# First setup work moved off VectorE, fewer constant products, and a new order of the ends, in an attention and slot layer

## What was changed

- W_v's last column is negated and added by ScalarE (`values_setup`), instead of subtracted by VectorE; W_shell's is subtracted by GpSimd (`shell_setup`). The bias copies stay on VectorE (`biases_setup`).
- W_outT, omegaT, the two value biases and the two shell biases have signals of their own, and omegaT is issued ahead of the biases; `weights_setup` waits for each where it is needed, for the biases only in its second half.
- The first norm's four tiles are split, two on ScalarE and two on VectorE (`norm_setup`).
- Four constant products instead of six.
- On each engine the written-out steps ahead of the loop and behind it are in a new order. Only VectorE's first lines of it are shown.

```diff
+const const_chain ln_half wv_neg wv_shift wv_bias wsh_shift wsh_bias wv wo bv om wsh bsh w wf wi
...
+                if b == 0:
+                    e.wait_ge(s["ln_half"], 2)
...
-                for _ in range(6):
+                for _ in range(4):
...
             def weights_setup(c):
                 if c == 0:
                     e.wait_ge(s["const"], 1)
-                    e.wait_ge(s["wa"], 16 * 3)
-                    e.wait_ge(s["shifted"], SHIFTED)
+                    e.wait_ge(s["wo"], 16)
+                    e.wait_ge(s["wv_shift"], 2)
+                else:
+                    e.wait_ge(s["wv_bias"], 1)
+                    e.wait_ge(s["bv"], 16 * 2)
                 p, _ = G.take(s["wcast"], 2 * c + 4)
                 at["setup_mm", c] = p
                 cs = slice(c * 128, c * 128 + 128)
                 columns_of(p, 0, [(wv_n[:, z, cs], woT[:, z, :]) for z in range(2)] + [(last, boutr)][:c])
+                e.wait_ge(s["wsh_bias" if c else "wsh_shift"], 1)
                 columns_of(p, 256, [(wsc[:, cs], ident[0:65, 0:65])])
+                if c == 0:
+                    e.wait_ge(s["om"], 16)
                 columns_of(p, 322, [(wsc[0:64, cs], omT)]).then_inc(s["setup_mm"], 1)
...
-            load(woT, chunks(a["W_outT"]), "wa")
-            load(bvc, a["b_v"], "wv")
-            load(boutr, row(a["b_out"]), "wa")
-            load(omT, a["omegaT"], "wa")
+            load(woT, chunks(a["W_outT"]), "wo")
+            load(omT, a["omegaT"], "om")
+            load(bvc, a["b_v"], "bv")
+            load(boutr, row(a["b_out"]), "bv")
+
+            def values_setup():
+                e.wait_ge(s["wv"], 16)
+                e.activation(negated.unsqueeze(2), wv_n[:, :, D - 1:D], ACT.Copy, scale=-1.0).then_inc(s["wv_neg"], 1)
+                e.wait_ge(s["wv_neg"], 1)
+                for z in range(2):
+                    e.activation(wv_n[:, z, 0:D - 1], wv_n[:, z, 0:D - 1], ACT.Identity,
+                                 bias=negated[:, z:z + 1], scale=1.0).then_inc(s["wv_shift"], 1)
...
-                for t in range(4):
+                for t in range(4 if b else 2):
...
-            def values_setup():
-                e.wait_ge(s["wv"], 16 * 2)
-                for z in range(2):
-                    e.tensor_scalar(wv_n[:, z, 0:D - 1], wv_n[:, z, 0:D - 1], wv_n[:, z, D - 1:D], None,
-                                    ALU.subtract).then_inc(s["shifted"], 1)
-                e.wait_ge(s["shifted"], 2)
-                e.tensor_copy(wv_n[:, :, D - 1:D], bvc.unsqueeze(2)).then_inc(s["shifted"], 1)
-
-            def shell_setup():
-                e.wait_ge(s["wsh"], 16 * 4)
-                e.tensor_scalar(wsc[:, 0:D - 1], wsc[:, 0:D - 1], wsc[:, D - 1:D], None,
-                                ALU.subtract).then_inc(s["shifted"], 1)
-                e.wait_ge(s["shifted"], 4)
-                e.tensor_copy(wsc[:, D - 1:D], bsc).then_inc(s["shifted"], 1)
...
+            def biases_setup():
+                e.wait_ge(s["wv_shift"], 2)
+                e.wait_ge(s["bv"], 16 * 2)
+                e.tensor_copy(wv_n[:, :, D - 1:D], bvc.unsqueeze(2)).then_inc(s["wv_bias"], 1)
+                e.wait_ge(s["wsh_shift"], 1)
+                e.wait_ge(s["bsh"], 16 * 2)
+                e.tensor_copy(wsc[:, D - 1:D], bsc).then_inc(s["wsh_bias"], 1)
+
+            def norm_setup():
+                e.wait_ge(s["ln_b"], 1)
+                for t in (2, 3):
+                    e.tensor_scalar(xn[:, 0, t, 0:D - 1], X[:, 0, t, 0:D - 1], rs[:, 0, 1, t:t + 1],
+                                    rs[:, 0, 2, t:t + 1], ALU.mult, ALU.add).then_inc(s["ln_half"], 1)
...
-            clear_setup(); ln_stats(0, 0, 0); ln_stats(0, 0, 1); scale_a_setup(); values_setup()
-            shell_setup(); ln_stats(0, 1, 0); ln_stats(0, 1, 1); scale_b_setup(); weights_high()
-            weights_low(0); weights_low(1); xn_low(0, 0, 0); ln_stats(1, 0, 0); xn_low(0, 0, 1)
...
+            clear_setup(); ln_stats(0, 0, 0); ln_stats(0, 0, 1); scale_a_setup(); biases_setup()
+            ln_stats(0, 1, 0); ln_stats(0, 1, 1); norm_setup(); weights_high(); scale_b_setup()
+            weights_low(0); weights_low(1); ln_stats(1, 0, 0); xn_low(0, 0, 0); xn_low(0, 0, 1)
...
+            def shell_setup():
+                e.wait_ge(s["wsh"], 16 * 2)
+                e.tensor_scalar(wsc[:, 0:D - 1], wsc[:, 0:D - 1], wsc[:, D - 1:D], None,
+                                ALU.subtract).then_inc(s["wsh_shift"], 1)
...
-                load(bsc[0:64, :], column(a["b_shell"]), "wsh")
-                load(bsc[64:65, :], row(a["b_charge"]), "wsh")
+                load(bsc[0:64, :], column(a["b_shell"]), "bsh")
+                load(bsc[64:65, :], row(a["b_charge"]), "bsh")
...
```

More of the change, by code:

```diff
@@ L184, in build @@
         bvc = stg[:, 0:2]
+        negated = stg[:, 4:6]
         boutr = stg[0:1, 8:8 + D]
@@ L717, in _ @@
[L717 to L726, removed]
@@ L727, in _ @@
-            proj(4, 0, 1); proj(4, 0, 2); logits(3, 0); xn_t(4, 1, 1); values(2, 7); proj(4, 0, 3)
-            proj(4, 1, 0); e_t(3, 0); proj(4, 1, 1); proj(4, 1, 2); xm_t(2, 0, 0); e_t(3, 1); proj(4, 1, 3)
-            slot_v(0); values(3, 0); xm_t(2, 0, 1); logits(3, 1); out_mm(0, 0); e_t(3, 2); hidden(2, 0)
+            proj(2, 0, 2); proj(2, 0, 3); logits(1, 0); xn_t(3, 0, 0); values(0, 7); proj(2, 1, 0); e_t(1, 0)
+            xn_t(3, 0, 1); e_t(1, 1); proj(2, 1, 1); proj(2, 1, 2); logits(1, 1); e_t(1, 2); xm_t(0, 0, 0)
@@ new lines, in _ @@
+            values(1, 0); values(1, 1); e_t(1, 3); proj(2, 1, 3); values(1, 2); e_t(1, 4); xm_t(0, 0, 1)
+            logits(1, 2); q_t(2); xm_t(0, 1, 0); values(1, 3); xm_t(0, 1, 1); e_t(1, 5); hidden(0, 0)
+            values(1, 4); hidden(0, 1); z_t(2); e_t(1, 6); xn_t(3, 1, 0); values(1, 5); route(0)
+            xn_t(3, 1, 1); values(1, 6); proj(3, 0, 0); rt_t(0); proj(3, 0, 1); phi(2); e_t(1, 7)
+            proj(3, 0, 2); proj(3, 0, 3); logits(2, 0); xn_t(4, 0, 0); values(1, 7); proj(3, 1, 0); e_t(2, 0)
@@ new lines, in _ @@
+            e_t(2, 1); proj(3, 1, 1); xm_t(1, 0, 0); logits(2, 1); xm_t(1, 0, 1); values(2, 0); proj(3, 1, 2)
+            proj(3, 1, 3); gather(0); e_t(2, 2); values(2, 1); hidden(1, 0); gi_t(0); e_t(2, 3); q_t(3)
+            values(2, 2); xm_t(1, 1, 0); values(2, 3); e_t(2, 4); gx_rz(0); xm_t(1, 1, 1); logits(2, 2)
+            e_t(2, 5); z_t(3); hidden(1, 1); xn_t(4, 0, 1); values(2, 4); values(2, 5); al_t(0); route(1)
+            gx_n(0); e_t(2, 6); proj(4, 0, 0); rt_t(1); values(2, 6); phi(3); e_t(2, 7); proj(4, 0, 1)
@@ L730, in _ @@
+            proj(4, 0, 2); xn_t(4, 1, 0); logits(3, 0); xn_t(4, 1, 1); values(2, 7); proj(4, 0, 3)
+            proj(4, 1, 0); proj(4, 1, 1); proj(4, 1, 2); e_t(3, 0); proj(4, 1, 3); xm_t(2, 0, 0); slot_v(0)
+            xm_t(2, 0, 1); e_t(3, 1); values(3, 0); out_mm(0, 0); logits(3, 1); e_t(3, 2); hidden(2, 0)
             gather(1); out_mm(0, 1); e_t(3, 3); values(3, 1); gi_t(1); values(3, 2); xm_t(2, 1, 0)
-            xm_t(2, 1, 1); e_t(3, 4); gx_rz(1); q_t(4); hidden(2, 1); z_t(4); logits(3, 2); route(2); gx_n(1)
@@ L732, in _ @@
-            rt_t(2); values(3, 3); e_t(3, 5); al_t(1); values(3, 4); values(3, 5); e_t(3, 6); e_t(3, 7)
-            slot_v(1); values(3, 6); values(3, 7); phi(4); gather(2); logits(4, 0); out_mm(1, 0); gi_t(2)
+            xm_t(2, 1, 1); q_t(4); gx_rz(1); e_t(3, 4); hidden(2, 1); z_t(4); logits(3, 2); route(2); gx_n(1)
+            rt_t(2); values(3, 3); e_t(3, 5); values(3, 4); values(3, 5); al_t(1); e_t(3, 6); e_t(3, 7)
+            slot_v(1); values(3, 6); values(3, 7); phi(4); gather(2); out_mm(1, 0); logits(4, 0); gi_t(2)
@@ L747, in _ @@
[L747 to L756, removed]
@@ new lines, in _ @@
+            xm_t(13, 0, 1); xm_t(13, 1, 0); proj(15, 1, 2); proj(15, 1, 3); values(14, 1); e_t(14, 3)
+            xm_t(13, 1, 1); hidden(13, 0); values(14, 2); hidden(13, 1); e_t(14, 4); values(14, 3); q_t(15)
+            logits(14, 2); route(13); z_t(15); e_t(14, 5); rt_t(13); al_t(12); values(14, 4); slot_v(12)
+            e_t(14, 6); values(14, 5); values(14, 6); e_t(14, 7); phi(15); gather(13); logits(15, 0)
+            out_mm(12, 0); gi_t(13); values(14, 7); e_t(15, 0); gx_rz(13); xm_t(14, 0, 0); values(15, 0)
@@ new lines, in _ @@
+            e_t(15, 1); gx_n(13); xm_t(14, 0, 1); logits(15, 1); out_mm(12, 1); e_t(15, 2); e_t(15, 3)
+            values(15, 1); xm_t(14, 1, 0); hidden(14, 0); xm_t(14, 1, 1); e_t(15, 4); values(15, 2)
+            hidden(14, 1); logits(15, 2); route(14); values(15, 3); rt_t(14); slot_v(13); values(15, 4)
+            e_t(15, 5); e_t(15, 6); e_t(15, 7); values(15, 5); al_t(13); values(15, 6); values(15, 7)
+            gather(14); out_mm(13, 0); gi_t(14); gx_rz(14); xm_t(15, 0, 0); xm_t(15, 0, 1); gx_n(14)
@@ L761, in _ @@
+            xm_t(15, 1, 0); xm_t(15, 1, 1); hidden(15, 0); hidden(15, 1); end_route(0); al_t(14); end_route(1)
```

(68 more changed lines are left out.)

239 lines of the change are left out of this document (86 added, 153 removed).

## What the kernel has to compute

```python
h = layernorm(x)
q = tanh(h @ W_charge.T + b_charge)[..., 0]
shell = h @ W_shell.T + b_shell
shell = shell / maximum(norm(shell), 1e-12)
proj = shell @ omega.T + rff_bias
phi_s = concatenate([cos(proj), sin(proj)]) * rff_scale
phi = (phi_c[..., :, None] * phi_s[..., None, :]).reshape(b, n, -1) @ W_combine.T
attn = softmax(where(causal, phi @ phi.T * T / temp, -inf))
x = x + (attn @ (h @ W_v.T + b_v)) @ W_out.T + b_out
# then on layernorm(x): top-8 routing to 64 slots, one GRU step of the slots,
# and the slot values gathered back to the tokens and added to x
```

## Baseline

| quantity | value |
|---|---|
| median of 3 runs | 689.54 us (689.33 to 690.92) |
| profiled execution | 689.16 us, its span 687.4 us |
| TensorE busy | 672.4 us, 98% |
| VectorE busy | 602.4 us, 88% |
| ScalarE busy | 514.5 us, 75% |
| GpSimd busy | 389.2 us, 57% |
| TensorE busy from 100 to 200 us | 96.52 us |
| TensorE busy from 200 to 560 us | 359.93 us |
| one 128x255 pass of the first norm on ScalarE | 599 ns (mean of 128) |

### One profiled run, no edit

How to read it: one execution, slowest core, us unless ns; L and a number is a source line. 1 busy time by engine, 2 the same in 40 slices (tenths; PEclk the granted TensorE clock), 3 DMA queues, 4 the chain that set the end, 5 groups by cost and what they waited for, 6 DMA issues and landing times.

```text
span 687.4 us, 15845 instructions
## 1 busy us (share of the span) xinstructions
PE 672.4 (98%) x4626; PEld 541.2 (79%) x4626; DVE 602.4 (88%) x1989; ACT 514.5 (75%) x1478; POOL 389.2 (57%) x830
## 2 busy tenths in 40 slices
PE   8999999999899999999999999999999999999996
PEld 4867878787697987879798787979878787978774
DVE  6788998797989898998989899898989989899975
ACT  3979889777596996959688695968879596885461
POOL 3727867362665647376565737556583756655310
PEclk9999999999999999999999999999999999999999
DMA  8343020204233050323215042421504232121004
GB/s 235 111 154 93 1 62 1 63 2 138 48 104 81 23 157 9 122 63 118 67 40 146 2 126 60 123 63 56 130 1 131 56 123 62 62 62 63 1 28 157
DMA packets 49115, 54.11 MB, mean 79 GB/s; under 512 B 6212, under 2 KB 40582, under 8 KB 49030
## 3 DMA queue, kind: packets, MB, share of 16 engines
q1 hardware_dynamic: 48260, 52.57, 27.7%
q10 hardware_dynamic: 770, 0.53, 0.3%
HBM read 20.58 MB, written 16.78 MB: 54 GB/s over the span
## 4 chain that ended last, share of the span: by engine, by line
PE 85%; DVE 3%; SPq 3%; POOL 2%; ACT 2%; issue 2%; DMA 1%; POOLq 0%; DVEq 0%; ACTq 0%
PE ps L321 17%; PE ps L349 16%; PE ps L443 15%; PE ps L476 6%; PE ps L546 6%; PE ps L415 6%; PE ps L641 4%; PE ps L531 4%; PE ps L488 2%; SPq L1704 2%; PE ps L392 2%; PE ps L398 2%; PE ps L617 2%; PE ps L395 2%; PE ps L308 1%
## 5 line engine op out<-in xcount | busy, mean ns | idle before, releaser
L241 POOL TENSOR_TENSOR Z<-Z,QB 128x512 f32<-128x512 f32 x60 | 77.4, 1289 | 81.1 <-ACT Z L834 79.3
L779 ACT ACTIVATE xn<-X,rs 128x255 f32<-128x255 f32 x128 | 66.4, 599 | 71.3 <-POOL rs L1549 71.3
L443 PE MATMUL ps<-Vh,Eh 128*128 128x256 f32 x320 | 88.7, 304 | 0.1
L349 PE MATMUL ps<-W1h,xh 128*128 128x354 f32 x256 | 88.7, 347 | 0.0
L349 PE MATMUL ps<-W1h,xl 128*128 128x354 f32 x256 | 83.3, 325 | 0.6 <-DVE xl L1039 0.5
L349 PE MATMUL ps<-W1l,xh 128*128 128x354 f32 x256 | 83.0, 324 | 0.0
L443 PE MATMUL ps<-Vl,Eh 128*128 128x256 f32 x320 | 80.8, 280 | 0.0
L845 ACT ACTIVATE E<-ps,nmax 128x128 f32<-128x128 f32 (+3 forms) x128 | 68.0, 537 | 9.3 <-DVE nmax L1095 9.0
L1046 DVE TENSOR_TENSOR Vl<-ps,Vh 128x256 fp32r<-128x256 f32 x128 | 53.5, 421 | 23.0 <-ACT Vh L804 20.6
L1103 DVE TENSOR_TENSOR El<-ps,Eh 128x128 fp32r<-128x128 f32 (+3 forms) x128 | 61.8, 483 | 12.4 <-ACT Eh L855 11.0
L268 POOL TENSOR_SCALAR xm<-X,rs 128x256 f32<-128x256 f32 x124 | 69.8, 576 | 2.4 <-POOL rs L1558 1.2
(11 more groups left out here) (245 smaller groups left out, 1960.0 us busy)
## 6 DMA issues: line engine op xcount, KB each, us to landing
X<-in_x SPq DMA_DIRECT2D x32, 512.0 KB, 4.5
xmT<-Z SPq DMA_DIRECT2D x120, 128.0 KB, 2.3
out_x<-X SPq DMA_DIRECT2D x30, 512.0 KB, 3.3
out_x<-X SPq DMA_DIRECT2D x4, 256.0 KB, 2.5
X<-in_gru_whhT SPq DMA_DIRECT2D x1, 768.0 KB
wih<-in_gru_wihT SPq DMA_DIRECT2D x1, 768.0 KB, 5.7
X<-in_W_v ACTq DMA_DIRECT2D x1, 256.0 KB, 4.4
X<-in_W_outT ACTq DMA_DIRECT2D x1, 256.0 KB
```

Of the source, the lines that this page charges most:

```text
L241: e.tensor_tensor(Z[:, i + 1, :], Z[:, i, :], QB[:, :], ALU.mult).then_inc(s["zm"], 1)
L349: ins = e.matmul(p[:, 0:FEATS], x[:, d, c, t * 128:t * 128 + 128], w[:, c, :], start=j == 0, stop=j == 5)
L443: ins = e.matmul(p[:, 0:D], w[:, r % 2, j * 128:j * 128 + 128], v[:, (2 * k + d) % 4, j, :], start=z == 0, stop=z == len(parts) - 1)
L779: ins = e.activation(xn[:, d, t, 0:D - 1], X[:, b % NX, t, 0:D - 1], ACT.Identity, bias=rs[:, d, 2, t:t + 1], scale=rs[:, d, 1, t:t + 1])
```

## On the chip

Change in run time: -0.48%.

The changed kernel takes 686.78 us (median of 6 runs, 686.13 to 687.58). The kernel before, run again on the same chips, takes 689.75 us (6 runs, 689.33 to 690.92). The ratio is 0.9952, with an interval of 0.9941 to 0.9964: by the ratio it is faster by 0.48%, by the two medians by 2.97 us (0.43%).

What follows compares the result with a forecast made beforehand. The prediction took TensorE, busy 98% of the span, to bound the kernel. From 689.54 us it took 0.4 us for the start and 0.6 us for the new order, giving 688.5 us, range 685.6 to 691.6.

Steps and rivals of the forecast that it cites:

- within 0.3%: Outcome case for the whole kernel: measured time within 0.3% of the kernel before, chance 0.48.
- faster by over 0.3%: Outcome case for the whole kernel: faster than the kernel before by over 0.3%, chance 0.32.
- 0.4 us from the start: Start of the kernel: about 0.4 us of the 1.0 us lead stays, from VectorE's backlog after the slot setup.
- 0.6 from the order: First three pairs and tail: the new order of work gains 0.6 us, uncertain by about 2 us either way.
- TensorE bounds the kernel: Whole kernel: TensorE is busy 98% of the span.
- the middle has nothing to win: Middle of the kernel: it has no idle time to win.
- only idle time can shrink: TensorE: only its idle time can shrink, at the start, the stretch up to about 200 us and the tail.
- The start's gain: Start: first real projections come some 1.0 us earlier, most given back as TensorE's slot setup waits behind tau's load.
- The constant products end at 7.1 us: Start, TensorE: without four of 12 passes, 0.70 us each, they end at about 7.1 us, later if early passes are longer.
- the first setup product starts at about 8.3: Start, TensorE: with subtractions moved to ScalarE and GpSimd, it can start at about 8.3 us instead of 9.69.
- The tail, idle 8.15 us: Tail: TensorE idle 8.15 of 48 us, named with the first three pairs as where the new order could gain.
- The way to the slower side: First three pairs or tail: new order holds back a buffer or result; tail idle grows 2.4 us, giving 691.9 us.

## Review

### Why the prediction was right on the total and wrong on the place

The main cause of the 2.97 us is the new order of the written-out steps between about 93 us and the loop, on all four engines at once. With that order alone, and the old setup, start and tail, the kernel took 686.56 us against 689.12 (0.9951, 0.9934 to 0.9967), a ratio that can't be told from that of the change (0.9952). That all four engines have to take part is shown only in so far as the one try with two of them lost time. In the trace TensorE's step that opens the loop, the feature map of pair 4, moved from 180.35 us to 177.42. Between the feature maps of pairs 1 and 4 the same products take 3.18 us less, 2.33 of it idle time of TensorE. Most of the waits that shrank lie between 160 and 180 us: 0.75 us for ScalarE's sine, 0.32 for its GELU, 0.41 and 1.53 for VectorE before; 0.31 for ScalarE, 0.21 and 0.80 for VectorE after. The sine's input leaves VectorE 3.72 us earlier (157.84 against 161.56 us), because its steps for pair 4 were moved ahead of other work of VectorE; TensorE takes the transposes of pair 4's charge, which must have read their tile before the sine overwrites it, 3.44 us earlier (158.11 against 161.55); and ScalarE takes the sine ahead of a copy of attention weights.

The forecast was 688.5 us in a range of 685.6 to 691.6, with "within 0.3%" as the likeliest case. The measured 686.78 lies in the range, but the outcome was "faster by over 0.3%", which had a chance of 0.32. That it lies in the range is owed to a range of 3 us to either side: of the two terms of the gain, 0.4 us from the start and 0.6 from the order, the runs show no gain for the first and 3.13 us for the second. Point by point:

- TensorE bounds the kernel, and the middle has nothing to win. Right: idle time from 182 to 600 us is 0.08 us before and 0.10 after. That only idle time can shrink didn't hold: busy time between the same two steps fell by 0.85 us (110.14 to 109.29).
- The start's gain is given back where the slot setup waits for tau. Right in kind. The forecast let 0.4 us of 1.0 stay. With the new setup alone the kernel took 690.0 us against 689.51 (1.0004, 0.9994 to 1.0014): no gain is seen, and 0.4 us is the most that the interval allows. In that run's trace the first projection came 1.68 us earlier and the slot setup at 26.38 us instead of 26.14, because tau released GpSimd at 24.70 us instead of 24.34.
- The constant products end at 7.1 us and the first setup product starts at about 8.3. They ended at 7.05, and the setup product came at 7.81, behind a wait of 0.76 us for the load of W_outT. The 7.1 was luck: it took all passes as 0.70 us, but their weight loads follow each other every 0.85 us at first and every 0.43 later, and the change of pace came at 5.6 us in the changed kernel's trace and at 7.5 in that of the kernel before, where the eighth pass wasn't done at 7.1 us. The setup product half a microsecond earlier than forecast was without effect.
- The new order gains 0.6 us. This is the term that was mis-sized. With the new order alone and the old setup the kernel took 686.38 us against 689.51, a gain of 3.13 us, five times as much. The idle 3.00 us between 151 and 182 us stood in the kernel before's trace; the forecast gave a size for the idle time of the tail alone.
- The tail, idle 8.15 us, was named as a place of gain. 0.64 of these 8.15 us lie behind the last instruction, and there was no gain: the lead of 2.92 us at 617 us was 2.5 at the end, and a wait of 0.55 us for a router step of VectorE became 1.15.
- The way to the slower side was that the new order holds a result back. It exists, and the runs show sizes for it: with the new order on ScalarE and VectorE only, behind 85 to 98 us, the kernel took 721.1 us; with it on all four engines but with VectorE's list cut 13 us ahead of TensorE's, 696.61. In both TensorE's granted clock fell as well (0.92 on average from 86 us to the loop, and 0.72 from 106 to 118 us), so that the same products took 10.18 and 3.52 us longer beside the waits. The change doesn't meet it.

The rival, that a part of the new order carries the gain by itself, fell in each form that was tried; a single engine's list wasn't. With the new order only from 151 us on, TensorE's waits behind 160 us shrank by 1.67 us and one new wait of 1.65 us for VectorE's residual add stood at 158.55 us: 689.39 against 689.34. With the new order only from 93 to 151 us, the old waits behind 160 us were all there: 688.58 against 689.22, which isn't clear of the noise (0.9973 to 1.0007). Together the two gave 2.56 us. With the old order kept up to 107 us instead of 93 the kernel took 688.56 us against 689.34, as GpSimd's step for the second half of the selection weights came at 114.14 us, 5.26 us later than in the changed kernel, and TensorE waited for it. The new order up to 93 us is worth 0.63 us (688.49 against 689.12, 0.9978 to 0.9998), and that is the rest.

Which single exchange of two steps is worth how much between 93 us and the loop wasn't tried and stays open. So does whether the new tail costs anything. From pair 15's feature map to the end the changed kernel's trace takes 70.90 us and that of the new order alone 70.84; nine kernels with the old tail take 70.40 to 71.00. A change in the number of ScalarE's table loads, which lie in the waits before, is ruled out: there are 57 in the traces of both kernels.

### What to carry to other kernels

Where engines work through lists of steps in a fixed order, look for idle time of the bounding engine in each short stretch, here 3.00 of 31 us between two stretches without any, and not only at the ends; an average of 98% busy hides it. Change the order on all engines that take part, from a place where all are equally far, or the engine that runs ahead waits for one that still follows the old list. And time won ahead of a wait for a load was worth nothing here: look first for the load that closes the stretch.

### What the runs showed of the hardware

The clock. In the trace after, TensorE stood idle for 0.76 us ahead of 7.81 us and 0.22 us ahead of 9.12 us, and from 12 to 15 us the granted clock was 0.52, the 1.2 GHz level: eight transposes took 1.97 us instead of 1.09, and the first 354-column pass 0.86 us instead of 0.43. The Trainium skill, "TensorE: Matmul & The Clock Gate", section "What's actually happening", has it that the default state of the clock is throttled and that activity releases it, at 1.2 and 2.4 GHz; the doubled pass agrees with those two levels. With the new setup and the old order, the same four constant products were followed by idle times of only 0.12 us (at 7.23) and 0.32 us (at 8.45), and the same pass took 0.43 us. That a longer idle time made the clock fall is only read from these two traces, and no run varied it by itself. A lower clock went with waits in two more: it was 0.72 from 106 to 118 us in the kernel whose VectorE list was cut 13 us early, where no wait was longer than 2.62 us, and 0.92 from 87 to 212 us in the kernel with the new lists on two engines only, where none was longer than 2.59. There the same products took 3.52 and 10.18 us more of busy time than before, on top of 6.74 and 20.52 us more of idle time. Of the 1.28 us by which the changed kernel's first projection comes later than that other one's (14.48 against 13.20), 0.37 were there at the first transposes (12.23 against 11.86); the other 0.91 came in the slow stretch. The dip cost nothing in the end: TensorE still waited 0.35 us ahead of the slot setup, behind tau.

The constant products. In the nine traces of kernels that have six of them, the weight loads of their passes follow each other every 0.85 us at first and every 0.43 us later, and the change comes anywhere from 4.7 to 7.5 us, with the same code. So what these products take isn't fixed by their number.

The spread of a start. Seven kernels with the same code up to 85 us reach pair 1's feature map at 66.23, 66.30, 66.58, 66.67, 66.84, 67.29 and 67.80 us in their profiled executions, 1.57 us apart. The load of tau decides this: GpSimd goes on behind it at 24.34, 24.43, 24.64, 24.77, 24.92, 25.41 and 25.92 us in the same traces, in the same order, and from TensorE's slot setup behind it to that feature map it is 40.09 to 40.26 us in each. It is also why a lighter start can't be passed on. A single trace can't judge a difference of that size at the start. Differences within a trace can be better, but not everywhere: from 115 us to the loop the five kernels that have the new order there agree to 0.04 us (2.65, 2.66, 2.68, 2.68 and 2.69 us won), while from 66 to 86 us the seven kernels take from 19.16 to 20.10 us with the same code.

A load's landing. With the new setup GpSimd goes on behind tau at 24.91 us (the changed kernel) and 24.70 us (the setup alone), where the kernel before has 24.34. Both lie within the spread of the seven traces above, in which no load was changed, so the later landing can't be put down to the new setup. From the issue of the load to that step it is 5.31 and 5.18 us in these two and 4.53 to 5.05 us in the nine traces with the old setup; two traces are too few to call that an effect.
